# Row maxima as a 97th row of the score contraction, brought there by a transfer

## What was changed

The 32 maxima of a query are transposed without repetition, VectorE negates them (32 x 128), and one transfer for each half of the key groups puts them as row 96 into the stacked queries, 16 KB into one partition. Row 96 of the stacked keys is set to ones by GpSimd after the first stage. The score tile is then one matmul of 97 rows. `group_sel`, `in_group`, `in_place` and `shift` go, and so does the copy of the maxima. The first transpose moves from the sixth to the third step of the last query projection, the second into the first value block, between the sums and the contexts.

```diff
@@ sync
+            def place_shift(gg):
+
+                row = STACK * HD
+                sp.wait_ge(negated_ready, gg + 1)
+                sp.dma_start(q_stack[gg][row:row + 1, :, :, :].bitcast(F32).rearrange("p b j (r t) -> p (b j r) t", r=REP),
+                             neg_max[gg][0:NH, :].bitcast(F32)).then_inc(shift_placed[gg], 16)
...
                 if gg == 0:
                     for n in range(KD + SLOTS + 2, NW):
                         load_weight(n)
+                    place_shift(0)
+            place_shift(1)
@@ gpsimd
             pool.wait_ge(positions_summed, 2 * NCH)
+            row = STACK * HD
+            g.memset(k_stack[row:row + 1, :, :, :, :].bitcast(F32), 1.0).then_inc(key_ones_set, 1)
+            pool.wait_ge(key_ones_set, 1)
@@ vector
-            ch.mark(v.tensor_reduce(in_place[:, :], ident[:, :].rearrange("p (a r) -> p r a", r=REP), AX.X, ALU.add))
-            ch.link(v.tensor_reduce(in_group[:, :], ident[:, :].rearrange("p (q g r) -> p g q r", g=NG, r=REP),
-                                    AX.XY, ALU.add))
             dve.wait_ge(positions_summed, 2 * NCH)
-
-            ch.mark(ts(group_sel[:, :, :], bcast(in_group[:, :], 2, P), NH / P, None, ALU.mult))
...
-            def shifts(gg):
+            def negate_maxima(gg):
                 dve.wait_ge(maxima_turned, gg + 1)
-                stt(shift[gg][:, :, :], bcast(bank[MAX_BANK][:, 0:P], 1, REP), -1.0, bcast(in_place[:, :], 2, P),
-                    ALU.mult, ALU.mult).then_inc(shift_ready, 1)
-
-            def copy_maxima(gg):
-
-                dve.wait_ge(rows_maxed, 8 + 8 * gg)
-                v.tensor_copy(row_max[:, gg, 1:, :], bcast(row_max[:, gg, 0, :], 1, P // NH - 1)).then_inc(maxima_repeated, 1)
+                ts(neg_max[gg][0:NH, :], bank[MAX_BANK][0:NH, 0:P], -1.0, None, ALU.mult).then_inc(negated_ready, 1)
...
             for n in range(3, 8):
                 maximum(n)
-            copy_maxima(0)
-            shifts(0)
-            copy_bf(REP + 2)
+            queries_bf(REP + 2)
+            negate_maxima(0)
+            queries_low(REP + 2)
             copy_bf(REP + 3)
             for n in range(8, 16):
                 maximum(n)
-            copy_maxima(1)
+            negate_maxima(1)
...
             for h in range(2 * len(UNITS)):
                 invert(h)
-                if h == 0:
-                    shifts(1)
@@ tensor
-                    if t == NPJ - 1 and k == KD - 3:
+                    if t == NPJ - 1 and k == 2:
                         transpose_maxima(0)
...
                 if n == 8 + ROWBANKS.index(MAX_BANK):
-                    pe.wait_ge(shift_ready, 1)
+                    pe.wait_ge(negated_ready, 1)
...
             def transpose_maxima(gg):
-                pe.wait_ge(maxima_repeated, gg + 1)
-
-                nc.tensor.transpose(bank[MAX_BANK][:, 0:P], row_max[:, gg, :, :].rearrange("p c h -> p (c h)"), ident[:, :])\
+                pe.wait_ge(rows_maxed, 8 + 8 * gg)
+
+                nc.tensor.transpose(bank[MAX_BANK][0:NH, 0:P], row_max[:, gg, :], ident[:, :])\
...
                 if j == 0:
-                    pe.wait_ge(shift_ready, gg + 1)
+                    pe.wait_ge(shift_placed[gg], 16)
+                    pe.wait_ge(key_ones_set, 1)
...
-                rows = slice(0, STACK * HD)
-                mm(dst[:, :], k_stack[rows, b, gg, j, :], q_stack[gg][rows, b, j, :], start=True, stop=False)
-                mm(dst[:, :], group_sel[:, b * GJ + j, :], shift[gg][:, :, :].rearrange("p r q -> p (r q)"),
-                   start=False, stop=True).then_inc(scores_ready, 1)
+                rows = slice(0, STACK * HD + 1)
+                mm(dst[:, :], k_stack[rows, b, gg, j, :], q_stack[gg][rows, b, j, :], start=True, stop=True)\
+                    .then_inc(scores_ready, 1)
...
                 ins.then_inc(probs_summed, 1)
+                if i == 0:
+                    transpose_maxima(1)
...
             values(0)
-            transpose_maxima(1)
             values(1)
```

More of the change, by code:

```diff
@@ L106, in build @@
         half_pi = sb("half_pi", [P, 1])
-        in_group = sb("in_group", [P, NG])
-        in_place = sb("in_place", [P, REP])
         rb_all = sb("rb_all", [P, NE])
@@ L156, in build @@
                 ("q_stack0", [P, NB, GJ, REP * T], F32R), ("kv_tok", [P, NB, 2, KVB, HD], F32),
-                ("q_bf", [P, NB, GG, REP, T], BF16), ("k_bf", [P, NB, GG, T], BF16), ("x_tok", [P, NB, D], F32),
-                ("group_sel", [P, NG, P], F32R)]
-        w_hi, w_lo, q_hi, q_lo, k_stack, q_stack0, kv_tok, q_bf, k_bf, x_tok, group_sel = [sb(*k, stack=eb) for k in kept]
+                ("q_bf", [P, NB, GG, REP, T], BF16), ("k_bf", [P, NB, GG, T], BF16), ("x_tok", [P, NB, D], F32)]
+        w_hi, w_lo, q_hi, q_lo, k_stack, q_stack0, kv_tok, q_bf, k_bf, x_tok = [sb(*k, stack=eb) for k in kept]
         xt_hi = sb("xt_hi", [P, KD, NT], F32R, stack=eb)
@@ L175, in build @@
         rinv = sb("rinv", [P, 512], stack=ec)
-        shift = [sb(f"shift{n}", [P, REP, T], F32R, stack=ec) for n in range(GG)]
+        neg_max = [sb(f"neg_max{n}", [P, T], F32R, stack=ec) for n in range(GG)]
         o_hi = [sb(f"o_hi{n}", [P, D], F32R, stack=ec) for n in range(NB)]
         h2_t = [q[:, :, :, :].bitcast(F32).rearrange("p b r t -> p (b r) t") for q in (q_hi, q_lo)]
-        row_max = sb("row_max", [P, GG, P // NH, NH], stack=ec)
+        row_max = sb("row_max", [P, GG, NH], stack=ec)
         rw = sb("rw", [P, KD, NE], stack=ec)
@@ L183, in build @@
         bo_all = sb("bo_all", [P, D], stack=ec)
-        sb("room", [P, 256], stack=ec)
+        sb("room", [P, 1216], stack=ec)
         for name, shape, dt in kept:
@@ L284, in build @@
         rows_maxed = sem("rows_maxed")
-        maxima_repeated = sem("maxima_repeated")
         maxima_turned = sem("maxima_turned")
-        shift_ready = sem("shift_ready")
+        negated_ready = sem("negated_ready")
+        shift_placed = [sem(f"shift_placed{n}") for n in range(GG)]
+        key_ones_set = sem("key_ones_set")
         scores_ready = sem("scores_ready")
@@ L929, in maximum @@
                 h0 = (b * GJ + j) * REP
-                v.tensor_reduce(row_max[:, gg, 0, h0:h0 + REP], bank[ROWBANKS[n % 4]][:, :].rearrange("p (r k) -> p r k", r=REP),
+                v.tensor_reduce(row_max[:, gg, h0:h0 + REP], bank[ROWBANKS[n % 4]][:, :].rearrange("p (r k) -> p r k", r=REP),
                                 AX.X, ALU.max).then_inc(rows_maxed, 1)
-            def shifts(gg):
+            def negate_maxima(gg):
                 dve.wait_ge(maxima_turned, gg + 1)
-                stt(shift[gg][:, :, :], bcast(bank[MAX_BANK][:, 0:P], 1, REP), -1.0, bcast(in_place[:, :], 2, P),
-                    ALU.mult, ALU.mult).then_inc(shift_ready, 1)
-            def copy_maxima(gg):
-                dve.wait_ge(rows_maxed, 8 + 8 * gg)
-                v.tensor_copy(row_max[:, gg, 1:, :], bcast(row_max[:, gg, 0, :], 1, P // NH - 1)).then_inc(maxima_repeated, 1)
+                ts(neg_max[gg][0:NH, :], bank[MAX_BANK][0:NH, 0:P], -1.0, None, ALU.mult).then_inc(negated_ready, 1)
             copy_bf(2)
@@ L1270, in project_out @@
                     pe.wait_ge(rows_maxed, 16)
-                    pe.wait_ge(shift_ready, GG)
+                    pe.wait_ge(negated_ready, GG)
                 if b == 1 and gg == 0:
```

## The program it belongs to

```python
h = _L0_tok_ref(...)                       # 16 x 128 x 1024
x = _layernorm(h, axis=-1)
q = jnp.dot(x, Wq)                         # 32 heads of 32
k, v = ...jnp.dot(x, Wkv)...               # 8 groups of 32; t is the axis that the layout calls batch
scores = jnp.einsum('bhqd,bhkd->bhqk', q, k)
scores = jnp.where(causal, -jnp.inf, scores)
weights = jax.nn.softmax(scores * (1.0 / HD ** 0.5), axis=-1)
ctx = jnp.einsum('bhqk,bhkd->bhqd', weights, v)
h = h + jnp.dot(ctx, Wo) + bo
```

## Where the time went without the edit

| what | before |
|---|---|
| time, median of 3 runs | 209.18 us (208.42 to 210.57) |
| time of the profiled execution | 205.19 us |
| its span, slowest core (core 5) | 202.9 us |
| spans of the 8 cores | 199.4 to 202.9 us |
| granted TensorE clock, means of the cores | 0.900 to 0.946 |
| TensorE (matmul) busy | 155.9 us, 77% of the span |
| VectorE busy | 141.2 us, 70% |
| GpSimd busy | 120.9 us, 60% |
| ScalarE busy | 90.9 us, 45% |
| chain that ended last, by engine | TensorE 51%, GpSimd 22%, issue 8%, transfers 7%, VectorE 5% |

### Its profile

How to read it: one execution, slowest core, us unless ns; L and a number is a source line. 1 busy time by engine, 2 the same in 40 slices (tenths; PEclk the granted TensorE clock), 3 DMA queues, 4 the chain that set the end, 5 groups by cost and what they waited for, 6 DMA issues and landing times.

```text
span 202.9 us, 3459 instructions; the slowest of 8 cores (199.4 to 202.9 us)
## 1 busy us (share of the span) xinstructions
PE 155.9 (77%) x1312; PEld 131.3 (65%) x1312; DVE 141.2 (70%) x281; ACT 90.9 (45%) x155; POOL 120.9 (60%) x115
## 2 busy tenths in 40 slices
PE   0093059002839988899999999998999799999983
PEld 0093059002839988799999999778553558588750
DVE  5799999960290896386844679366659898946864
ACT  5685944368561552393730435150652523102251
POOL 4693899806999999049993596045249525801010
PEclk9999999955795999999999999996999999999997
DMA  4983000000000000005777389970480000000005
GB/s 74 244 266 146 3 0 3 0 0 2 0 3 0 3 0 3 0 3 128 220 227 207 123 180 259 205 224 1 103 206 1 3 0 0 3 0 0 2 0 208
DMA packets 8736, 15.49 MB, mean 76 GB/s; under 512 B 3024, under 2 KB 4304, under 8 KB 8720
## 3 DMA queue, kind: packets, MB, share of 16 engines
q1 hardware_dynamic: 8720, 15.27, 27.9%
HBM read 11.08 MB, written 1.05 MB: 60 GB/s over the span
## 4 chain that ended last, share of the span: by engine, by line
PE 51%; POOL 22%; issue 8%; DMA 7%; DVE 5%; ACT 3%; SPq 3%; DVEq 0%; POOLq 0%; ACTq 0%
PE bank L1134 7%; POOL dec L452 5%; POOL e_re L465 4%; POOL e_im L467 4%; PE bank L1283 4%; POOL e_re L464 4%; DMA wkv<-w_kv 4%; PE bank L1126 4%; PE bank L1285 4%; PE bank L1284 4%; POOL e_im L469 3%; DMA q_stack<-q_hi 3%; PE bank L1158 3%; PE bank L1160 3%; PE bank L1159 2%
## 5 line engine op out<-in xcount | busy, mean ns | idle before, releaser
L1104 PE MATMUL bank<-g_re,e_re 64*128 64x128 f32 (+1 forms) x256 | 30.2, 316 | 29.7 <-ACT x_t L586 13.9
L371 POOL TENSOR_TENSOR w_lo<-raw,w_hi 128x1024 fp32r<-128x1024 f32 x16 | 37.7, 2383 | 15.6 <-ACT w_hi L622 15.5
L1104 PEld LDWEIGHTS bank<-g_re,e_re 64*128 64x128 f32 x256 | 24.1, 225 | 30.7 <-issue 24.9
L1104 PE MATMUL bank<-g_im,e_im 64*128 64x128 f32 (+1 forms) x256 | 29.2, 307 | 0.0
L1104 PEld LDWEIGHTS bank<-g_im,e_im 64*128 64x128 f32 x256 | 24.0, 225 | 0.0
L836 DVE BATCH_NORM_STATS2 bst<-bank 128x6 f32<-128x512 f32 x20 | 12.9, 688 | 9.4 <-PE bank L1126 8.5
L514 POOL TENSOR_SCALAR_AFFINE_SELECT p_t<-p_t 128x1024 f32<-128x1024 f32 x8 | 8.7, 1092 | 17.8 <-ACT p_t L674 17.8
L1158 PE MATMUL bank<-xt_hi,w_hi 128*128 128x256 f32 x64 | 19.3, 302 | 0.0
L622 ACT ACTIVATE w_hi<-raw 128x1024 fp32r<-128x1024 f32 x16 | 16.6, 1054 | 5.1 <-DMA raw<-w_q 5.1
L1160 PE MATMUL bank<-xt_hi,w_lo 128*128 128x256 f32 x64 | 18.8, 294 | 0.0
L814 DVE TENSOR_TENSOR g_re<-bank,k_re 128x480 f32<-128x480 f32 (+1 forms) x11 | 7.0, 637 | 16.9 <-PE bank L1104 16.9
(11 more groups left out here) (183 smaller groups left out, 406.6 us busy)
## 6 DMA issues: line engine op xcount, KB each, us to landing
raw<-w_q SPq DMA_DIRECT2D x8, 512.0 KB, 5.9
raw<-w_out SPq DMA_DIRECT2D x8, 512.0 KB, 5.5
q_stack<-q_hi SPq DMA_DIRECT2D x16, 128.0 KB, 3.1
q_stack<-q_lo SPq DMA_DIRECT2D x8, 128.0 KB, 2.8
out<-h SPq DMA_DIRECT2D x4, 256.0 KB, 2.0
c_all<-c_in SPq DMA_DIRECT2D x1, 640.0 KB, 6.7
wkv<-w_kv SPq DMA_DIRECT2D x1, 512.0 KB, 7.8
bo_all<-bo SPq DMA_DIRECT2D x1, 512.0 KB, 5.9
```

Source lines behind the costliest of these rows:

```text
L371: ops.tensor_tensor(w_lo[:, n % KD, :], raw[n % SLOTS][:, :], w_hi[:, n % KD, :].bitcast(F32), ALU.subtract)\
L1104: ins = mm(bank[u * 2 + h][:, cols], e1[c % E1_BUFS][rows, i, :], gt[u][rows, cols], start=first, stop=not first, skip_group_check=True)
```

## Forecast, written ahead of the run

TensorE was taken to set the pace between 143 and 172 us. Removed selector matmuls gain 3.1 us, the two transfers cost 0.7 and 0.4 us, so 2.0 us gained: likeliest 207.3 us, between 205.4 and 209.6 us.

## On the chip

Change in run time: +1.2%.

| | before | after |
|---|---|---|
| time, median of 18 runs each | 207.30 us (202.94 to 221.01) | 208.34 us (205.21 to 217.83) |
| time over the time before | | 1.0116, interval 1.0063 to 1.0168 |
| time of the profiled execution | 205.19 us | 207.48 us |
| its spans, fastest and slowest core | 199.4 and 202.9 us | 198.4 and 205.7 us |
| first score matmul to the start of the last projection matmul | 47.5 us in every core | 44.4 us (core 7) to 47.5 us (core 6) |

The kernel became slower by 1.2%. Ratios here, and every figure called undisturbed, leave out executions in which the cores of one die took over 1% longer than those of the other at a lower clock, or that took over 1.5% more than the fastest of the same kernel. Over all 18 runs the medians are 0.5% apart, the same way.

The account below looks back on a forecast made before the run.

Parts of the forecast that it names:

- Eight selector matmuls go from the loop: Stretch interleaved with row-maximum tiles, where TensorE alone paces: eight removed matmuls, each 0.24 us, gain 1.9 us.
- The first transfer costs 0.7 us: Ahead of the first score tile: negated row lands at 142.8 to 143.6 us, against a start at 142.97 us; 0.7 us charged.
- Five of the other eight selector matmuls count: One ahead of the third unit's first exponential, four between the projections: 1.2 us gained; the rest hide behind exponentials.
- The second transfer costs 0.4 us: Behind the first sums: negated row lands at 3.7 to 4.5 us, value blocks end near 4.3 us; 0.4 us charged.
- The rival: Each transfer takes over 4 us, both starts slip 2 us, TensorE idles, next projection late: 210.5 us; no chance of its own.
- The sum: 2.0 us gained: Whole kernel: 3.1 us from removed selector matmuls less 0.7 and 0.4 us for two transfers, just under 1%.

## Review

### Why the prediction was right on some parts and wrong on the sum

The prediction was 207.3 us, between 205.4 and 209.6 us, with 0.12 for slower by over 1%. Measured were 208.34 us, inside the range, and a time 1.0116 times that of before (1.0063 to 1.0168): slower by 1.2%. That the number lies in the range is luck: it was 2.0 us taken off a median of three runs, 209.18 us, and over 18 runs the kernel before takes 207.30 us, so that the same sum would have given 205.3 us.

**The main cause**, as far as the runs show it. The selector matmuls did a second service: with them TensorE kept its full clock (granted 1.00, 2.4 GHz) in this part of the kernel. Without them some of the cores fall to half (0.50, 1.2 GHz), and the time is that of the slowest of eight. That taking matmuls away is enough to lose time is shown: with the eight of the first two units (whose scores are interleaved with row-maximum tiles: the loop) taken out of the kernel before and nothing else done, it became slower by 1.2% (1.0122, interval 1.0038 to 1.0205), as the change did, and its slowest core came to stand 4.6 us behind the median core, against 1.8 us before and 5.1 us in the change. One of its eight traced cores ran that loop at half clock and took 12.21 us for it, the other seven 8.54 to 8.56 us. With every score matmul of the change issued twice, seven of eight cores had 1.00 throughout, the distance was 2.6 us and the ratio 1.0056.

The counts agree. Twice the shortfall of a core's mean clock times its span is the time at half clock that it amounts to. Over all runs, 49 to 60 us of it came up in 68 of 584 cores of kernels whose loop lacks the second matmul, and in 9 of 848 of kernels that have it. In the eight executions of the change that went into the ratio the slowest core has 44.3 to 50.8 us of it each time, in 25 of the kernel before that were measured beside the runs 26.4 to 43.9 us.

The Trainium skill (TensorE: Matmul & The Clock Gate, section "Part 1: The HAM clock gate") says of this clock that "the default state is throttled, and activity releases the throttle". The traces agree: with less work in the same stretch the granted clock went from 1.00 to 0.50 or 0.51.

Step by step:

- *Eight selector matmuls go from the loop, at 0.24 us each: 1.9 us gained, as TensorE alone paces there.* Too much. With these eight taken out of the kernel before, the way from the end of the query projection to the first value sums went from 9.99 to 8.61 to 8.64 us where the clock held: 1.4 us. The rest is waits that then show, as that of a row-maximum tile for VectorE's low part of the queries (0.59 us in one of these cores).
- *The first transfer costs 0.7 us.* Right as a wait, wrong as a cost. In five of eight cores the scores start 0.71 to 0.75 us behind the projection, where it was 0.07 us. But the way to the first value sums is 8.47 to 8.54 us in all eight, also in two whose scores start without a wait, and 8.47 us with the transfer sent ahead of its time. The two errors cancel: together the steps gave 1.5 us, where 1.9 - 0.7 = 1.2 us was forecast.
- *Five of the other eight selector matmuls count, 1.2 us.* Right where the clock holds: from the first score of the third unit (the third of four groups of four score tiles) to the first matmul of the output projection it went from 3.51 to 3.27 us, and the projection, with the fourth unit in it, from 30.92 to 29.97 us.
- *The second transfer costs 0.4 us.* Right in the middle: from the first value sums to the first matmul of the output projection it takes 7.39 to 7.90 us, where 7.48 us less one matmul of 0.24 us would be 7.24 us, so 0.15 to 0.66 us. Both charges lay above what the prediction's own rows give (at most 0.6 and 0.2 us).
- *The rival, transfers of over 4 us from the negation.* It didn't come: they landed 2.1 to 3.0 us after their issue.
- *The sum: 2.0 us gained.* Here it failed. The two cores that kept 1.00 in this stretch gained 2.3 and 2.4 us from the end of the query projection to the last matmul of the output projection. The step that failed is that the gain was counted at an unchanged clock, and as if every core had it. Six of eight cores had a granted clock of 0.66 to 0.84 from 155 to 165 us, behind the third unit, where before had 1.00 in all, and their output projections took 31.4 to 32.8 us instead of 29.97: 1.5 to 2.8 us given back. That leaves 0.5 to 1.1 us to five of them and 0.8 us of loss to the sixth. The rest, a slowest core 5.1 us behind the median one, is what makes the kernel slower.

What stays open. How the slowest cores of the change come about is argued from the counts, not seen. Half clock in the loop was traced in one core of eight of the kernel before without the loop's selectors and in nine of sixteen cores of two kernels whose transfers carry a constant and need not wait for the maxima, but in none of the 32 traced cores of the change and of its three variants whose transfers still wait for the maxima and whose loop has no second matmul. With the third unit's score matmuls issued twice the clock behind it was 1.00 in all eight cores, and the slowest core still stood 4.9 us behind the median one. The slowest core of the profiled execution had late queries and 6.5 us of half clock ahead of the scores, which kernels of both kinds have: it was 1.9 us later at the first score than the slowest core of before, gained 0.7 us in the changed stretch, and lost 1.6 us behind it. Whether late queries cost more in the change is a rival that no run settles; by itself it does not explain a kernel that differs from the one before only by eight matmuls behind that point. Nor is it known why transfers that need not wait make the drop in the loop more frequent, or how much of the loss is the transfers' and how much the clock's, as the intervals of 1.0056 and 1.0116 overlap.

### What to carry to other kernels

Before matmuls are removed from a stretch in which TensorE sets the pace, read its granted clock and ask what is left to hold it: here four removed matmuls of 0.24 us went with 1.5 us or more lost in the next stretch in six of eight cores. On eight cores count a change by what it does to the slowest: a gain of 2 us in the good cores is worth little where, by the counts, one core in ten falls into a long stretch at half clock. A test for it is cheap: put the removed work back as matmuls whose result is overwritten and see whether the spread of the cores closes. And test the terms of a sum apart: here a gain taken too large and a wait that cost nothing hid each other.

### What the runs showed of the hardware that was not expected

- Busy by the profile's count is no sign of a held clock. In the kernel before without the loop's eight selector matmuls, from 143 to 157 us, core 7 counts 14.00 of 14.00 us busy at 0.51, with 60 matmuls; core 6, at 1.00, counts 12.92 us with 81.
- The clock fell with hardly a gap, and the gap does not tell which core falls. In core 5 after, the idle time ahead of the first projection matmul is 1.03 us, and that matmul already took 0.77 us, where the longest of its kind in core 4 took 0.504 us. Core 4, with 1.04 us idle at the same place, kept 1.00.
- A third level of the granted clock held for the four cores of one die. On the chip where the loop was tried, core 0 of the change with every score matmul issued twice shows it in 15 us of dense projection:

```profile
121.00:136.00 15.00, 15.00 (x111) 12.95 (x110) 10.34 (x22) 5.75 (x10) 5.05 (x3) 0.81 0.74 203
```

Cores 0 to 3 have 0.81 or 0.82 there and cores 4 to 7 have 1.00, in both kernels of that chip; in the trace of before all eight have 1.00. The Trainium skill (TensorE: Matmul & The Clock Gate, section "Part 1: The HAM clock gate") tells of a peak-current limit that takes a whole die to 13/16 of the clock. The trace agrees in level and extent, with 0.81 in one die.
- Packets of 2,048 bytes between partitions took 145 to 148 ns in the change and 137 to 141 ns in before, on average while the second half of the queries is stacked. Moving tiles by 64 bytes brought the change's back to 139 ns, but the same move in before did not raise its 140 ns; the cause is open, and the time didn't follow.
